# V = h2·Wv formed in the first layer instead of a projection behind the attention, in a two-layer graph kernel

## What was changed

Wv, scaled by a power of two and split into f16 high and low (`wv_sp`), is applied to h2 in the first layer: at tile 28 of the next chunk TensorE forms V in 24 matmuls of 256 columns in the banks of the MLP's output, ScalarE writes the high part to `v_hi`, VectorE the low part to `v_lo` between the thresholds and the transposition of the next chunk. The DMAs from h2 into `v_hi` and `v_lo` go. The second MLP matmul waits for the low part. In the second layer the scaling copies, transposes, copies and f32 projections go; at the start of the next chunk VectorE adds the scaled sums to x straight from the banks. The loads of x and the stores stand behind the second adjacency load of a chunk, and SyncE's loop is unrolled.

```diff
+V_AT = 28
...
+        def v_product(c):
+            pe.wait_ge(h2_copied, DH * (c + 1))
+            for t in range(TC):
+                n = 0
+                for o in range(DH):
+                    for a, b in ((0, 0), (0, 1), (1, 0)):
+                        last = nc.tensor.matmul(mlp_ps[:, t, :], h2t[:, o, a, bass.ds(c * CH + t * P, P)],
+                                                wv_sp[:, o, b, :], start=(n == 0), stop=(n == 5))
+                        n += 1
+            last.then_inc(v_done, 1)
...
                 if k in TR_H2_AT:
                     transpose_h2(c - 1, [TR_H2_AT.index(k)])
+                if k == V_AT:
+                    v_product(c - 1)
...
         def mlp_down(c):
             if not (isinstance(c, int) and c == 0):
-                pe.wait_ge(x2_added, c)
+                pe.wait_ge(v_lo_done, c)
...
             if not first:
                 copy_h2t(c - 1)
+                v_high(c - 1)
             mlp_in(c)
...
+        def v_high(c):
+            act.wait_ge(v_done, c + 1)
+            nc.scalar.activation(v_hi[:, bass.ds(c * TC, TC), 0:D], mlp_ps[:, :, :], ACT.Copy, scale=1.0 / H_SCALE)\
+                .then_inc(v_hi_done, 1)
...
             if more:
                 thresholds(c + 1)
+            if not first:
+                v_low(c - 1)
+            if more:
                 transpose_chunk(c + 1)
+        def v_low(c):
+            dve.wait_ge(v_hi_done, c + 1)
+            k = bass.ds(c * TC, TC)
+            nc.vector.scalar_tensor_tensor(v_lo[:, k, :], mlp_ps[:, :, :], 1.0 / H_SCALE, v_hi[:, k, 0:D],
+                                           ALU.mult, ALU.subtract).then_inc(v_lo_done, 1)
...
-            sp.dma_start(v_hi[:, bass.ds(c * TC, TC), 0:D], h2_st[:, 0, :, :]).then_inc(v_stored, 16)
-            sp.dma_start(v_lo[:, bass.ds(c * TC, TC), :], h2_st[:, 1, :, :]).then_inc(v_stored, 16)
...
-        def sums(c):
+        def rows_out(c):
             dve.wait_ge(pv_done, KT * (c + 1))
...
             rs_seq.begin(c)
             for t in range(TC):
-                last = nc.vector.tensor_single_scalar(r_sum[:, t, 0:1], pv_ps[t][:, D:D + 1], TINY, ALU.max)
+                last = nc.vector.tensor_scalar(r_sum[:, t, 0:1], pv_ps[t][:, D:D + 1], TINY, v_scale[:, 0:1],
+                                               ALU.max, ALU.mult)
             rs_seq.then(last)
-            nc.vector.reciprocal(r_sum[:, :, 1], r_sum[:, :, 0]).then_inc(rs_ready, 1)
+            rs_seq.then(nc.vector.reciprocal(r_sum[:, :, 1], r_sum[:, :, 0]))
             rs_seq.end()
-        def add_x2(c, t, bank=m_ps[1]):
-            dve.wait_ge(proj_done, TC * c + t + 1)
...
-            nc.vector.tensor_tensor(o_out[:, t, :], bank[:, D:2 * D], x2_in[:, t, :], ALU.add)\
-                .then_inc(out_ready, 1)
+            dve.wait_ge(x2_loaded, 16 * (c + 1))
...
+            for t in range(TC):
+                nc.vector.scalar_tensor_tensor(o_out[:, t, :], pv_ps[t][:, 0:D], r_sum[:, t, 1:2], x2_in[:, t, :],
+                                               ALU.mult, ALU.add).then_inc(out_ready, 1)
...
         def values(c, k):
             if k == 0 and not is0(c):
-                pe.wait_ge(o_ready, TC * c)
+                pe.wait_ge(out_ready, TC * c)
...
-                if not first and k in tr_at:
-                    transpose_o(c - 1, tr_at.index(k))
-                if not first and k in proj_at:
-                    project(c - 1, proj_at.index(k))
```

More of the change, by code:

```diff
@@ L50 @@
 NEG_FLOOR = -5.0e29
-TINY = 1e-30
+TINY = 1e-20
 ST_RING, X_RING, QK_RING = 8, 8, 2
@@ L125, in __init__ @@
         self.exp_scale = self.sb("exp_scale", [P, 1], F32)
-        self.wvt = self.sb("wvt", [P, DH, D], F32)
+        self.wv_sp = self.sb("wv_sp", [P, DH, 2, D], F16)
+        self.v_scale = self.sb("v_scale", [P, 1], F32)
         self.big = self.sb("big", [P, self.BIG], U8)
@@ L160, in layer0 @@
     h2t, v_hi, v_lo = mem.h2t, mem.v_hi, mem.v_lo
-    a_sp, exp_scale, wvt = mem.a_sp, mem.exp_scale, mem.wvt
+    a_sp, exp_scale, wv_sp, v_scale = mem.a_sp, mem.exp_scale, mem.wv_sp, mem.v_scale
     cut = Cut(mem.big)
@@ L216, in layer0 @@
     wq_sb, wk_sb, wv_sb, a_f = (act_t[:, i, :].rearrange("p (h d) -> p h d", h=DH) for i in range(4))
+    wvt_f = wq_sb
     b2_sb = hid_t[0:1, 0, 0:D]
     j_int = hid_t[:, 1, 0:KT].bitcast(I32)
-    a_abs = sb("a_abs", [P, 4], F32)
-    sc = sb("sc", [1, 4], F32)
+    a_abs = sb("a_abs", [P, 6], F32)
+    sc = sb("sc", [2, 6], F32)
     res_ps = mem.banks[:, 0:2, :]
@@ L229, in layer0 @@
     wvt_ps = mem.banks[:, 3, :].rearrange("p (h d) -> p h d", h=DH)
-    m_ps = mem.banks[:, 4, 0:P + 1]
+    m_ps = mem.banks[:, 4, 0:P + 2]
     b2_ps = mem.banks[:, 5, 0:D]
@@ L253, in layer0 @@
     ln2_ready, h2_relu, h2_hi, h2_lo = sem("ln2_ready"), sem("h2_relu"), sem("h2_hi"), sem("h2_lo")
-    h2_tr, h2_copied, v_stored = sem("h2_tr"), sem("h2_copied"), sem("v_stored")
+    h2_tr, h2_copied = sem("h2_tr"), sem("h2_copied")
+    v_done, v_hi_done, v_lo_done = sem("v_done"), sem("v_hi_done"), sem("v_lo_done")
     def rows(t, c):
@@ L333, in chunk @@
             sp.dma_start(x_in[:, :, :], rows(x, c)).then_inc(xin_loaded, 16)
-            if not first:
-                store_values(c - 1)
             if more2:
@@ L361, in adjacency_read, with rows_stored @@
             sp.wait_ge(tile_read, TC * NC)
-        def values_stored():
-            store_values(NC - 1)
+        def rows_stored():
             sp.wait_ge(x2_stored, 16 * NC)
-            sp.wait_ge(v_stored, 32 * NC)
-        return adjacency_read, (lambda: finish_rows(NC - 1)), values_stored
+        return adjacency_read, (lambda: finish_rows(NC - 1)), rows_stored
     def pool(pool):
@@ L606, in vector @@
+        setup = Chain(dve, setup_chain, 9)
         setup.begin(0)
         def setup_max():
-            dve.wait_ge(a_copied, 1)
-            nc.vector.tensor_reduce(out=a_abs[:, 0:1], in_=a_f, axis=AX.XY, op=ALU.max,
-                                    apply_absolute_value=True).then_inc(max_ready, 1)
+            dve.wait_ge(a_copied, 2)
+            for i, weights in enumerate((a_f, wvt_f)):
+                nc.vector.tensor_reduce(out=a_abs[:, i:i + 1], in_=weights, axis=AX.XY, op=ALU.max,
+                                        apply_absolute_value=True).then_inc(max_ready, 1)
@@ L614, in setup_scale @@
         def setup_scale():
             dve.wait_ge(row_done, 1)
[L617 to L621, removed]
+            setup.then(nc.vector.tensor_reduce(out=sc[:, 0:1], in_=m_ps[0:2, 0:P], axis=AX.X, op=ALU.max))
@@ L623, in setup_split @@
+            setup.then(nc.vector.tensor_scalar(sc[:, 0:1], sc[:, 0:1], 2.0 ** -40, 1.0 / 128, ALU.max, ALU.mult))
+            setup.then(nc.vector.reciprocal(sc[:, 1:2], sc[:, 0:1]))
+            setup.then(nc.vector.tensor_single_scalar(sc[:, 2:3].bitcast(U32), sc[:, 1:2].bitcast(U32), 0x7F800000,
+                                                      ALU.bitwise_and))
+            nc.vector.tensor_scalar(sc[:, 4:6], ident[0:2, 0:2], sc[:, 2:3], None, ALU.mult).then_inc(scale_ready, 1)
         def setup_split():
@@ L625, in setup_split @@
             dve.wait_ge(bc_done, 1)
-            setup.then(nc.vector.tensor_copy(a_abs[:, 2:3], m_ps[:, P:P + 1]))
-            setup.then(nc.vector.tensor_single_scalar(a_abs[:, 3:4], a_abs[:, 2:3], H_SCALE, ALU.mult))
-            setup.then(nc.vector.reciprocal(exp_scale[:, :], a_abs[:, 3:4]))
+            setup.then(nc.vector.tensor_copy(a_abs[:, 2:4], m_ps[:, P:P + 2]))
+            setup.then(nc.vector.tensor_single_scalar(a_abs[:, 4:5], a_abs[:, 2:3], H_SCALE, ALU.mult))
+            nc.vector.tensor_copy(v_scale[:, :], a_abs[:, 3:4])
@@ L629, in setup_split @@
+            setup.then(nc.vector.reciprocal(exp_scale[:, :], a_abs[:, 4:5]))
             setup.then(nc.vector.tensor_scalar(a_sp[:, :, 0, :], a_f, a_abs[:, 2:3], None, ALU.mult))
             nc.vector.scalar_tensor_tensor(a_sp[:, :, 1, :], a_f, a_abs[:, 2:3], a_sp[:, :, 0, :],
+                                           ALU.mult, ALU.subtract)
+            setup.then(nc.vector.tensor_scalar(wv_sp[:, :, 0, :], wvt_f, a_abs[:, 3:4], None, ALU.mult))
+            nc.vector.scalar_tensor_tensor(wv_sp[:, :, 1, :], wvt_f, a_abs[:, 3:4], wv_sp[:, :, 0, :],
@@ L653, in vector @@
         chunk(NC - 1, more=False)
-        return (lambda: ln2_stats(NC - 1)), (lambda: ln2_scale(NC - 1))
+        return (lambda: ln2_stats(NC - 1)), (lambda: ln2_scale(NC - 1)), (lambda: v_low(NC - 1))
     def scalar(act):
@@ L763, in scalar @@
         chunk(NC - 1, more=False)
-        return [lambda step=step: step(NC - 1) for step in (mlp_relu, ln2_std, ln2_rows, copy_h2t)]
+        return [lambda step=step: step(NC - 1) for step in (mlp_relu, ln2_std, ln2_rows, copy_h2t, v_high)]
     def tensor(pe):
@@ L814, in mlp_up @@
             if isinstance(c, int) and c == 0:
-                pe.wait_ge(setup_done, 2)
+                pe.wait_ge(setup_done, 1)
```

(101 more changed lines are left out.)

22 lines of the change are left out of this document (6 added, 16 removed).

## What the kernel has to compute

```python
h = relu(layernorm(x))
idx = top_k(adj.astype(float32), 16)[1]           # the first 16 neighbours, filled up with the lowest other indices
hidden = h + h[idx].sum(axis=1) / 16
x = x + relu(hidden @ W1 + b1) @ W2 + b2
h2 = relu(layernorm(x))
q, k, v = h2 @ Wq.T, h2 @ Wk.T, h2 @ Wv.T
scores = where(adj.T, q @ k.T, -1e30)
attn = where(adj.T, softmax(scores, axis=1), 0)
x = x + attn @ v
```

## Where the time went without the edit

| | before |
|---|---|
| time, median of 3 (lowest to highest) | 1296.68 us (1295.83 to 1297.95) |
| span of the profiled execution | 1294.8 us |
| busy TensorE matmul / weight load | 1153.8 us (89%) / 702.2 us (54%) |
| busy VectorE | 1181.1 us (91%) |
| busy ScalarE | 648.0 us (50%) |
| busy GpSimd | 534.3 us (41%) |
| chain that ended last | TensorE 57%, VectorE 23%, issue 13%, ScalarE 2%, DMA 2%, GpSimd 2% |

### One profiled run, no edit

The page is one execution under the profiler, slowest core; times in us unless marked ns, Lnnn a source line. Parts: engine busy times, 40 slices in busy tenths (PEclk is TensorE's granted clock), DMA queues, the critical chain, the costliest instruction groups (busy, mean ns, idle before and its releaser), DMA issues.

```text
span 1294.8 us, 20924 instructions
## 1 busy us (share of the span) xinstructions
PE 1153.8 (89%) x6801; PEld 702.2 (54%) x6801; DVE 1181.1 (91%) x1701; ACT 648.0 (50%) x903; POOL 534.3 (41%) x419
## 2 busy tenths in 40 slices
PE   0668697987979899979999999999999999989988
PEld 0324253533535355436666666666666656656776
DVE  8998989999999973999999989989989989999894
ACT  5755452636355322225555555555555555455495
POOL 5424433527253320014444434434434434444386
PEclk9979898989989899999999999999999999999999
DMA  9965261634525020210000200100100100100101
GB/s 227 226 172 131 82 138 57 162 79 115 134 93 129 33 62 28 66 49 25 26 26 20 61 19 24 57 16 24 57 16 24 57 16 24 57 25 17 42 1 49
DMA packets 86366, 86.32 MB, mean 67 GB/s; under 512 B 3873, under 2 KB 78898, under 8 KB 86322
## 3 DMA queue, kind: packets, MB, share of 16 engines
q1 hardware_dynamic: 86322, 85.75, 25.3%
HBM read 68.96 MB, written 12.58 MB: 63 GB/s over the span
## 4 chain that ended last, share of the span: by engine, by line
PE 57%; DVE 23%; issue 13%; ACT 2%; DMA 2%; POOL 2%; DVEq 1%; SPq 0%; POOLq 0%; ACTq 0%
PE banks L1273 18%; PE banks L791 8%; PE banks L1285 7%; PE banks L1289 7%; PE banks L1287 7%; DVE small L558 6%; DVE small L1081 4%; DVE small L510 4%; PE banks L821 3%; PE banks L831 3%; PE banks L1319 2%; POOL small L1028 1%; DVE small L1107 1%; DMA adj_pair<-in_adj 1%; DVE adj_pair L1057 1%
## 5 line engine op out<-in xcount | busy, mean ns | idle before, releaser
L1028 POOL TENSOR_TENSOR small<-small 128x512 f16<-128x512 f32 x256 | 330.7, 1297 | 414.8 <-ACT small L1202 398.0
L1273 PE MATMUL banks<-small,h2t 128*128 128x512 f16 x1536 | 369.7, 380 | 19.9 <-DVE big L1069 17.8
L1196 ACT ACTIVATE small<-small,exp_bias,exp_scale 128x512 f32<-128x512 f32 x256 | 207.5, 811 | 266.8 <-DVE small L1107 266.8
L791 PE MATMUL banks<-small,big 128*128 128x512 f16 x1024 | 259.1, 409 | 64.0 <-DVE small L558 62.0
L1285 PE MATMUL banks<-v_hi,small 128*128 128x257 f16 x1024 | 280.7, 274 | 4.2 <-ACT rows_c L1210 3.6
L1289 PE MATMUL banks<-v_hi,small 128*128 128x257 f16 x1024 | 280.4, 274 | 0.0
L1287 PE MATMUL banks<-v_lo,small 128*128 128x256 f16 x1024 | 280.0, 273 | 0.0
L1081 DVE TENSOR_TENSOR small<-small,big 128x512 f32<-128x512 f32 x248 | 269.3, 1086 | 0.5
L1273 PEld LDWEIGHTS banks<-small,h2t 128*128 128x128 f16 x1536 | 147.9, 98 | 169.7 <-DVE big L1069 31.7
L1107 DVE TENSOR_TENSOR small<-big,small 128x512 f32<-128x512 f32 x256 | 230.3, 910 | 3.1 <-DVE small L1100 3.0
L558 DVE SCALAR_TENSOR_TENSOR small<-small,j_col,big 128x512 f16<-128x512 f32 x256 | 209.2, 877 | 16.5 <-ACT small L677 13.5
(11 more groups left out here) (126 smaller groups left out, 887.6 us busy)
## 6 DMA issues: line engine op xcount, KB each, us to landing
adj_pair<-in_adj SPq DMA_DIRECT2D x32, 512.0 KB, 3.5
big<-in_adj SPq DMA_DIRECT2D x32, 512.0 KB, 9.2
adj_pair<-in_adj SPq DMA_DIRECT2D x64, 256.0 KB, 2.7
h2t<-in_x SPq DMA_DIRECT2D x8, 512.0 KB, 10.0
h_scratch<-big SPq DMA_DIRECT2D x8, 512.0 KB, 7.3
small<-h_scratch SPq DMA_DIRECT2D x8, 512.0 KB, 11.8
rows_a<-in_x SPq DMA_DIRECT2D x8, 512.0 KB, 4.7
x_scratch<-rows_b SPq DMA_DIRECT2D x8, 512.0 KB, 3.2
```

The source lines that it names most:

```text
L791: last = nc.tensor.matmul(res_ps[:, h, :], h_j[:, k, s, h * P:(h + 1) * P], st[:, k % ST_RING, :], start=(k == 0 and s == 0), stop=False)
L1028: nc.gpsimd.tensor_tensor(p_lo[:, slot, :], p_32[:, slot, :], p_hi[:, slot, :], ALU.subtract)\
L1196: nc.scalar.activation(p_32[:, slot, :], p_32[:, slot, :], ACT.Exp, bias=exp_bias[:, :], scale=exp_scale[:, :])\
L1273: last = nc.tensor.matmul(qk_ps[k % QK_RING][:, :], h2t[:, h, s, k * P:(k + 1) * P], t_q[:, h, u, :], start=(n == 0), stop=(n == 5))
```

## A guess before measuring

It took TensorE's path to bound first-layer chunks, with VectorE's added waits, and a busy VectorE to limit second-layer gains. 18 + 9 + 3 - 11 - 7.5 = +11.5 us gave 1308 us, range 1289 to 1321.

## Timing with the edit

Run time went up by 1.4%.

| | before | after |
|---|---|---|
| time, median (lowest to highest), us | 1297.32 (1295.83 to 1300.39) | 1316.27 (1311.86 to 1318.21) |
| ratio to before, 95% interval | | 1.0139 (1.0117 to 1.0161) |
| span of the profiled execution, us | 1294.8 | 1316.4 |
| busy TensorE / VectorE / ScalarE / GpSimd, us | 1153.8 / 1181.1 / 648.0 / 534.3 | 1154.0 / 1182.3 / 638.2 / 538.1 |

A forecast was written before the change was run, and what follows sets the result against it.

The forecast's parts named there:

- the wait in the first layer: First layer: VectorE waits for V's copy, subtracts, then transposes, 7.5 us against TensorE's 6; 1.5 us in six chunks, 9 us.
- The gain of the second layer: Second layer: 1.5 us less in each of seven chunks, 11 us, plus 7.5 from the last chunk and tail.
- The product: First layer, TensorE: V's 24 f16 matmuls ahead of the last three tiles add 2.6 us a chunk, 18 us in seven.
- Setup and seam: Longer setup and the last V at the seam between the layers: perhaps 3 us more.
- one step: Second layer: VectorE, busy 90.3 of 95.2 us, limits each of seven chunks to a gain of 1.5 us.
- The last chunk and the tail: End of the second layer: the last chunk, without masks, gains 3 us, the tail of 8.8 us about half, 4.5.
- The rival: Both layers: layer two gains 4 us in seven chunks, layer one hides the copy chain; 1282 to 1290 us; faster 0.23.
- the copy chain: First layer: ScalarE's V copy (about 1 us), VectorE's subtraction (1.2), then the adjacency transposition (5.3), 7.5 us from the product's end.

## Afterwards

### Why the prediction had the direction right and two terms too small

Forecast were 1308 us, 11.5 more than before; measured were 1316.3, 19 more (ratio 1.0139, 1.0117 to 1.0161). The time lies inside the stated range of 1289 to 1321 us. Its largest miss is the wait in the first layer. The gain of the second layer was also taken too small, by 2 us, and by that much the errors cancel, which is luck.

**The main cause is VectorE's order in the first layer.** The subtraction of V's low part stands in front of the transposition of the next chunk's adjacency, so VectorE waits for ScalarE's copy of V (5.67 us in the chunk read, 32.0 us in six chunks) and transposes only then, and the next chunk's tiles start late. With these two steps exchanged and nothing else, the kernel took 1294.82 us, 21.5 us less than the change as made and 0.2% faster than the kernel before. 20.7 us of that lie in the first layer, which without that exchange lost 36.1 us against the kernel before.

**The forecast saw this wait but priced it at 9 us.** It set VectorE's 7.5 us from the product's end to the end of the transposition against TensorE's 6 to the spread of the thresholds, 1.5 us in each of six chunks. The second figure held: the product ends at 422.45 us, ScalarE's copy of the spread at 428.56, 6.1 us. The first was too short, because it added instructions and left out the handovers: from 422.45 ScalarE's copy ends at 423.58, the subtraction begins at 423.78, the transposition ends at 430.25 and the first tile begins at 430.90, 8.45 us. That is 2.3 us over TensorE, 14 in six chunks. Beside it stands a step that the forecast did not have: the next adjacency block is loaded only when the transposition is done, its DMA then runs ahead of the rows for the third scan, and in these chunks VectorE waited 5.8 us for DMAs of scans' rows, and not at all with the order turned. 14 and 5.8 are near the 20.7 us. This split is read from the traces; no run tested the two parts one by one. TensorE's granted clock had a small part: in this chunk it fell to the lower level (0.50, 1.2 GHz, in 408 to 412 us) after 4 us in which the engine did nothing (400 to 404 us), and over the first layer's stretch its mean was 0.92, against 0.95 with the order turned. From the end of the thresholds to the end of the product it was 4.0 us on average, against 3.6, which makes 2 us in six chunks.

**The product was priced rightly and lies on the path.** 18 us were forecast for seven chunks. The product takes 2.62 us at a granted clock of 1.00 (2.4 GHz), 18.3 in seven. The Trainium skill, "TensorE: Matmul & The Clock Gate", section "Wait — 56ns, not 53.3ns?", gives N / 2.4 GHz plus about 2.5 ns from one matmul to the next; for 24 matmuls of 256 columns that is an estimate of 2.62 us, and the trace agrees. In the last chunk of the first layer, where no transposition follows, the interval grew by 2.7 us. With 8 of the 24 matmuls, the others left out, the kernel took 1303.20 us, 13.1 less than with all of them. With VectorE's order turned 15.4 us over the kernel before are left in seven chunks, 2.2 each.

**Setup and seam** were given 3 us and cost 3.7 and 2.5 us in the profiled executions. The setup varies from run to run: with the same code up to there it took 134.6 to 136.6 us in the traces of the changed kernel and its variants, and 132.9 and 133.6 us in two traces without the change, so its cost is 1 to 4 us.

**The second layer gained 20.7 us where 18.5 were forecast, but one step was wrong.** The forecast held the middle chunks to 1.5 us each, because VectorE was busy 90.3 of 95.2 us. They gained 2.5 us each (six chunks, 568.8 to 553.9 us). A busy share that high was no cap, because part of it is waiting inside the instructions: the inversion of the adjacency mask takes 0.41 us alone and 1.2 to 1.4 us when GpSimd's subtraction has begun before it, and the additions of x stood just ahead of it. The change took them away, and the 48 inversions of the six chunks fell from 39.1 to 24.7 us. VectorE's whole busy time there fell by 16.0 us (539.9 to 523.9), while its idle time stayed about the same (28.9 to 30.0 us). The Trainium skill, "SBUF — State Buffer", section "Who interferes with whom", says that VectorE and GpSimd share a pair of ports, and that where VectorE's instruction needs it too, whoever issues first has it for the whole instruction. The trace agrees as far as it shows: 0.41 us for the inversion that starts 0.1 us ahead, 1.21 us for the one that starts 0.23 us behind.

Work put back on either engine takes this gain away again. TensorE's transposes and projections, put back as idle work, cost 26.1 us (1342.33 us). Idle additions on VectorE in their old places cost 15.0 us (1331.26 us) and brought the long inversions back (39.7 us); two tiles earlier they cost nothing (1315.14 us). In the kernel before, its projections moved two tiles later took 14 us off the inversions, but VectorE's subtractions of the maximum became 17.6 us longer and the kernel 8.3 us slower (1305.26 us). So no run shows the shorter inversions alone in a kernel that keeps its projections, and how the 14.9 us of the six chunks divide between the two engines is not settled. Nor were the moved loads and stores and SyncE's unrolled loop tried by themselves. The last chunk and the tail were forecast at 7.5 us and gave 5.7: 3.9 in the tail, which has four scaled additions instead of transposes, copies and projections (8.8 to 4.9 us), and 1.9 ahead of it, where 3 had been given.

**The rival** of the forecast, 1282 to 1290 us, needed the copy chain to be hidden in the first layer and a gain of 4 us a chunk in the second. The first half is what the exchanged order brings, the second did not come: 2.5 us a chunk.

### What to carry to other kernels

A new step that waits for another engine belongs behind the work of its own engine that is ready; here its place in VectorE's order, not the work, decided between 1.4% slower and 0.2% faster. A chain that hops between engines is priced from end to start on a timeline, handovers included, and one then asks what its last step releases, here the next block's DMA. And an engine's busy share is no cap on a gain while its instructions lengthen under another engine's: compare the lowest and the mean duration of a group first.

### What was not expected of the hardware

The same inversion of 128 x 512 uint32 took from 0.41 to 1.4 us, by whether GpSimd's subtraction had begun before it (24 of 64 took about 1.2 us or more before the change, 6 after it); the running maximum of 128 x 512 f32, with two operands in SBUF, took 0.68 us or 1.64 in the same chunk. 28 additions of 0.41 us cost 15.0 us in one place and nothing when 24 of them stood two tiles ahead of it.
